# Group norms subtract the mean ahead of the root, filler matmuls change bank and place, and the hand-written order changes, in a fused convolution, attention and experts kernel

## What was changed

1. **Group norms.** `group_shift` and its tile nb are gone from the path behind the root. `xnorm` and `norm0` compute mean * 128 (in the units of the statistics) while POOL takes the root, and then apply (a - mean) * root in one instruction as before. `win` subtracts the mean before it waits for the root and multiplies after; nb, which ACT's `ynorm` still needs, is computed last. `wan` subtracts before and multiplies after the wait, and needs no third instruction.
2. **gn4.** The variance step (`gn4f`, now `residual_moments`) also writes -mean; ACT's share of `x1` adds it to the image and needs no root; DVE multiplies by the root and adds x in one instruction.
3. **Fillers.** `heat` writes into bank 6 (the contexts') and waits for the first convolution's outputs; there are six `heat` steps instead of three. Six instead of eight `warm` steps stand ahead of `gn1.0`; the total stays 16.
4. **Order.** `ORDER` is new. Moves that the text below speaks of:

| engine | before | after |
|---|---|---|
| PE | warm.0-7, gn1.0, warm.8-12, gn1.1, xnorm.0, warm.13-15, gn2.0 | warm.0-5, gn1.0, warm.6-9, xnorm.0, warm.10, 11, gn1.1, warm.12-14, gn2.0, warm.15 |
| DVE | gn1.1 before xnorm.0; gn1f.1 before gn2.0; bn.0 after norm0.0; gn2.1 before bnf.0 | xnorm.0 before gn1.1; gn2.0 before gn1f.1; bn.0 before xnorm.1; bnf.0 before gn2.1 |
| ACT | silu.0-2, ws.0-2, spr.0, silu.3 | spr.0, silu.0-2, ws.0-2, silu.3 |
| DVE | win.0, ws.3, w2.0; ws.4, ws.5, w2.1, gn3.2, gna.1 | ws.3, win.0, w2.0; w2.1, ws.4, gna.1, ws.5, gnaf.1, gn3.2 |
| POOL | gn3f.2, gnaf.1; gn4f.1, gn4f.2, gnaf.3 | gnaf.1, gn3f.2; gn4f.1, gnaf.3, gn4f.2 |
| PE | heat.0 after tok.0, heat.1 after gn4.1, heat.2 after fc.1 | heat.0 after tok.0, heat.1 before gn4.1, heat.2 after fc.0, heat.3 after s1row.0, heat.4 and 5 before t2.0 |
| ACT | xc.1, ln1.1, ln1.2, w3.3, coef.0; coef.1 ... xc.3 after fc.2 | w3.3, ln1.1, coef.0, xc.1, ln1.2; x1.3, xc.2, xc.3, coef.1 |
| DVE | coef.0, hn.1, att.0 | coef.0, att.0, hn.1, s1row.0 |
| ACT | l1.8, ln2.2; xt.2, ln2.3, l1.14 | ln2.2, l1.8; l1.14, xt.2, ln2.3 |
| PE, DVE | t2.2 after l1.21; xr.0 before d1.4; finish.0 after mix.25, finish.1 to 3 last | t2.2 after l1.17; xr.0 after d1.7; finish.0 after mix.15, finish.1 after mix.20, finish.2 after mix.29 |

```diff
-            def scale_residual(k):
-                act.wait_ge(gn4_shift_ready, k + 1)
-                r, nb = rstd(("gn4", k)), tile(f"gn4v{k}nb", P, PQ)
+            def centre_residual(k):
+                act.wait_ge(gn4_mean_ready, k + 1)
+                less = tile(f"gn4v{k}mean", P, PQ)
                 for i in range(PQ):
-                    A.activation(x1[:, k * PQ + i, :], image(k, i), ACT.Identity, bias=nb[:, i:i + 1],
-                                 scale=r[:, i:i + 1]).then_inc(x_scaled, 1)
+                    A.activation(x1[:, k * PQ + i, :], image(k, i), ACT.Identity, bias=less[:, i:i + 1]).then_inc(x_centred, 1)
...
-            def group_shift(name, n, rows=P, signal=None, unit=1.0):
+            def group_scale(name, n, rows=P):
                 t, _, _ = var_tiles[name]
                 dve.wait_ge(rstd_ready, VAR_AT[name])
-                ins = V.scalar_tensor_tensor(tile(t + "nb", rows, n), tile(t + "ms", rows, 2, n)[:, 0, :], -unit, rstd(name), ALU.mult, ALU.mult)
...
+                return rstd(name), tile(t + "ms", rows, 2, n)[:, 0, :]
+
+            def channel_means(name, n, sign):
+                t, _, _ = var_tiles[name]
+                mean = tile(t + "mean", P, n)
+                return mean, V.tensor_scalar(mean, tile(t + "ms", P, 2, n)[:, 0, :], sign * float(HALF_PIX), None, ALU.mult)
...
             def normalise_x(k):
-                r, nb = group_shift(("gn1", k), PK, unit=HALF_PIX)
+                mean, ins = channel_means(("gn1", k), PK, 1.0)
+                step(ins)
+                r, _ = group_scale(("gn1", k), PK)
                 for i in range(PK):
-                    V.tensor_scalar(xnorm[:, k * PK + i, :], xin[:, k * PK + i, :], r[:, i:i + 1], nb[:, i:i + 1],
-                                    ALU.mult, ALU.add).then_inc(xnorm_ready, 1)
+                    V.tensor_scalar(xnorm[:, k * PK + i, :], xin[:, k * PK + i, :], mean[:, i:i + 1], r[:, i:i + 1],
+                                    ALU.subtract, ALU.mult).then_inc(xnorm_ready, 1)
...
             def window_in(k):
-                r, nb = group_shift(("gn3", k), BQ, signal=gn3_shift_ready)
                 a = tile(f"win{k}", P, BQ, WIN)
-                step(V.scalar_tensor_tensor(a, tile(f"wmax{k}", P, BQ, WIN), 1.0 * WIN / PIX, each(r, P, BQ, WIN),
-                                            ALU.mult, ALU.mult))
-                V.tensor_tensor(a, a, each(nb, P, BQ, WIN), ALU.add).then_inc(stats_ready, 1)
+                mean = tile(f"gn3v{k}ms", P, 2, BQ)[:, 0, :]
+                step(V.scalar_tensor_tensor(a, tile(f"wmax{k}", P, BQ, WIN), 1.0 * WIN / PIX, each(mean, P, BQ, WIN), ALU.mult, ALU.subtract))
+                r, _ = group_scale(("gn3", k), BQ)
+                V.tensor_tensor(a, a, each(r, P, BQ, WIN), ALU.mult).then_inc(stats_ready, 1)
+                V.scalar_tensor_tensor(tile(f"gn3v{k}nb", P, BQ), mean, -1.0, r, ALU.mult, ALU.mult).then_inc(gn3_shift_ready, 1)
...
+            def residual_moments(k):
+                moments_finish(("gn4", k), PQ)
+                channel_means(("gn4", k), PQ, -1.0)[1].then_inc(gn4_mean_ready, 1)
+
             def residual1(k):
-                group_shift(("gn4", k), PQ, signal=gn4_shift_ready, unit=HALF_PIX)
+                r, _ = group_scale(("gn4", k), PQ)
                 for i in range(PQ):
-                    dve.wait_ge(x_scaled, PQ * k + i + 1)
-                    V.tensor_tensor(x1[:, k * PQ + i, :], x1[:, k * PQ + i, :], xin[:, k * PQ + i, :], ALU.add).then_inc(x1_ready, 1)
+                    dve.wait_ge(x_centred, PQ * k + i + 1)
+                    V.scalar_tensor_tensor(x1[:, k * PQ + i, :], x1[:, k * PQ + i, :], r[:, i:i + 1], xin[:, k * PQ + i, :],
+                                           ALU.mult, ALU.add).then_inc(x1_ready, 1)
...
             def keep_warm(n):
                 if n == 0:
-                    pe.wait_ge(y_ready, 8)
+                    pe.wait_ge(act0_ready, 4)
                 for _ in range(WARM):
-                    T.matmul(bank[Z1[0]][:], warm[:, 0:P], warm[:], start=True, stop=True)
+                    T.matmul(bank[CONTEXT][:], warm[:, 0:P], warm[:], start=True, stop=True)
```

More of the change, by code:

```diff
@@ L71 @@
 ORDER = [(s.split(".")[0], int(s.split(".")[1])) for s in """
[L72 to L83, removed]
@@ L84 @@
-    l2.24 l2.25 l1.26 l1.27 mix.2 mix.3 mix.4 mix.5 l2.26 l2.27 l1.28 l1.29 mix.6 mix.7 mix.8 mix.9 mix.10 mix.11 l1.30 l1.31 l2.28 l2.29
-    mix.12 mix.13 mix.14 mix.15 mix.16 mix.17 mix.18 mix.19 l2.30 l2.31 mix.20 mix.21 mix.22 mix.23 mix.24 mix.25 finish.0 mix.26 mix.27
-    mix.28 mix.29 mix.30 mix.31 finish.1 finish.2 finish.3
+    silu0.0 warm.0 warm.1 warm.2 warm.3 warm.4 warm.5 gn1.0 warm.6 gn1f.0 warm.7 warm.8 warm.9 xnorm.0 warm.10 warm.11 gn1.1 warm.12
+    warm.13 warm.14 gn2.0 silu0.1 gn1f.1 gn2f.0 warm.15 spr.0 bn.0 xnorm.1 norm0.0 conv.0 silu.0 conv.1 conv.2 conv.3 bnf.0 conv.4 gn2.1
@@ new lines @@
+    conv.5 conv.6 conv.7 gn2f.1 norm0.1 silu.1 silu.2 conv.8 ws.0 s2row.0 conv.9 conv.10 ws.1 ws.2 silu.3 gn3.0 conv.11 gn3f.0 conv.12
+    ws.3 win.0 w2.0 conv.13 conv.14 gna.0 gn3.1 gnaf.0 ynorm.0 gn3f.1 conv.15 conv.16 wan.0 w3.0 conv.17 silu.4 win.1 silu.5 gate.0 w2.1
+    ws.4 outp.0 gna.1 ws.5 gnaf.1 silu.6 gn3.2 gn4.0 wan.1 silu.7 gn3f.2 ynorm.1 ws.6 gn4f.0 win.2 w3.1 ws.7 w2.2 gn3.3 gna.2 tok.0 gn3f.3
+    x1.0 gnaf.2 gate.1 wan.2 heat.0 win.3 ynorm.2 ln1.0 gate.2 xc.0 w3.2 outp.1 ynorm.3 w2.3 heat.1 gn4.1 outp.2 gna.3 hn.0 hch.0 gn4f.1
@@ new lines @@
+    gn4.2 gnaf.3 gn4f.2 wan.3 x1.1 x1.2 fc.0 heat.2 w3.3 gate.3 tok.1 ln1.1 coef.0 score.0 att.0 xc.1 tok.2 hn.1 s1row.0 ln1.2 heat.3
+    outp.3 scan.0 hch.1 fc.1 gn4.3 cen.0 gn4f.3 ln2.0 heat.4 x1.3 xc.2 heat.5 xc.3 hn.2 coef.1 xn2.0 t2.0 score.1 att.1 tok.3 hch.2 ln1.3
+    xt.0 fc.2 d1.0 scan.1 cen.1 l1.0 l1.1 score.2 hn.3 l1.2 d1.1 l1.3 ln2.1 l2.0 d1.2 l2.1 hch.3 l1.4 coef.2 l1.5 xn2.1 d1.3 l2.2 l2.3
+    att.2 l1.6 l1.7 scan.2 fc.3 xt.1 l2.4 cen.2 d1.4 l2.5 score.3 ln2.2 l1.8 l1.9 l2.6 l2.7 coef.3 d1.5 l1.10 att.3 l1.11 l2.8 d1.6 xn2.2
@@ new lines @@
+    scan.3 l2.9 l1.12 cen.3 l1.13 d1.7 l2.10 l2.11 xr.0 l1.14 l1.15 xt.2 ln2.3 xr.1 t2.1 d1.8 l2.12 l2.13 xn2.3 l1.16 xr.2 l1.17 t2.2
+    l2.14 l2.15 l1.18 l1.19 xt.3 l2.16 d1.9 l2.17 l1.20 l1.21 xr.3 logits.0 l2.18 l2.19 l1.22 l1.23 wt.0 l2.20 l2.21 wb.0 wb.1 l1.24 l1.25
+    l2.22 l2.23 t2.3 mix.0 mix.1 l2.24 l2.25 l1.26 l1.27 mix.2 mix.3 mix.4 mix.5 mix.6 mix.7 mix.8 mix.9 l1.28 l1.29 l2.26 l2.27 mix.10
+    mix.11 mix.12 mix.13 mix.14 mix.15 l1.30 l1.31 l2.28 l2.29 finish.0 mix.16 mix.17 mix.18 mix.19 mix.20 finish.1 mix.21 l2.30 l2.31
@@ L87 @@
+    mix.22 mix.23 mix.24 mix.25 mix.26 mix.27 mix.28 mix.29 finish.2 mix.30 mix.31 finish.3
 """.split()]
@@ L553, in normalise_0 @@
             def normalise_0(k):
-                r, nb = group_shift(("gn2", k), PK, unit=HALF_PIX)
+                mean, ins = channel_means(("gn2", k), PK, 1.0)
+                step(ins)
+                r, _ = group_scale(("gn2", k), PK)
                 dve.wait_ge(pads_zeroed, k + 1)
```

24 lines of the change are left out of this document (9 added, 15 removed).

## The program it belongs to

```python
# split attention (ResNeSt) block
a = group_norm(x, 32);  a = silu(conv1x1(a))          # gn1, conv0
a = group_norm(a, 16);  a = silu(conv3x3(a, groups=4))  # gn2, conv1
y = group_norm(a, 2)                                    # gn3
w = mean over 8x8 windows of y, max over the radix
w = group_norm(silu(conv1x1(w)), 8)                     # gna
g = softmax(conv1x1(w), over the radix)                 # a gate
t = x + group_norm(conv1x1(sum over radix of y * g), 32)  # gn4, residual
# attention over the images, per pixel
H = layer_norm(t);  e = tanh(H fc + b) . score          # ln1
t = t + causal softmax average of H with weights e      # coef, att, scan
# experts
z = layer_norm(t)                                       # ln2
w = softmax(mean(z) Wr + br)
t = t + sum_e w_e (relu(bn(relu(bn(z W1_e)) W2_e)) Wo_e + bo_e)
```

## The kernel as it stood

| what | value |
|---|---|
| two timed runs | 145.55 and 147.96 us, median 146.75 |
| the profiled execution's own time | 147.81 us |
| its span (first to last instruction) | 146.0 us, so 1.81 us lie around it |
| busy share of the span | PE 83%, DVE 77%, ACT 55%, POOL 23% |
| chain that ended last, by engine | PE 43%, DVE 38%, ACT 10%, issue 4%, POOL 1% |

### Profiler output for the unedited kernel

How to read it: one execution, slowest core, us unless ns; L and a number is a source line. 1 busy time by engine, 2 the same in 40 slices (tenths; PEclk the granted TensorE clock), 3 DMA queues, 4 the chain that set the end, 5 groups by cost and what they waited for, 6 DMA issues and landing times.

```text
span 146.0 us, 2613 instructions
## 1 busy us (share of the span) xinstructions
PE 120.8 (83%) x881; PEld 53.0 (36%) x883; DVE 111.8 (77%) x383; ACT 80.8 (55%) x172; POOL 34.2 (23%) x34
## 2 busy tenths in 40 slices
PE   6988599999772248778676899999979999999991
PEld 2343223434221237245334552354334453223230
DVE  0487866575687979977997999899987439999951
ACT  4003030199649782658515667879599994656300
POOL 8022360202320650432905242104040000000000
PEclk9999869999999555999879999999999999999999
DMA  4995000000000000000000000000000000000232
GB/s 64 404 425 133 0 2 4 0 0 4 0 0 2 0 4 2 0 0 0 0 0 0 0 4 0 2 0 4 0 0 0 4 0 0 7 0 2 72 125 90
DMA packets 2813, 4.96 MB, mean 34 GB/s; under 512 B 240, under 2 KB 2416, under 8 KB 2672
## 3 DMA queue, kind: packets, MB, share of 16 engines
q1 hardware_dynamic: 2656, 4.60, 8.8%
q10 hardware_dynamic: 144, 0.20, 1.0%
HBM read 3.75 MB, written 1.05 MB: 33 GB/s over the span
## 4 chain that ended last, share of the span: by engine, by line
PE 43%; DVE 38%; ACT 10%; issue 4%; POOL 1%; DVEq 0%; ACTq 0%; POOLq 0%
PE bank L1025 10%; PE bank L874 8%; PE bank L1013 6%; PE bank L1000 5%; PE bank L822 4%; DVE ctxs L712 4%; PE bank L835 4%; DVE h L745 3%; ACT more L374 3%; DVE hn L673 3%; ACT y L366 3%; DVE x L661 2%; DVE ctxs L700 2%; DVE s_ln1sq L667 2%; DVE y L651 2%
## 5 line engine op out<-in xcount | busy, mean ns | idle before, releaser
L1000 PE MATMUL bank<-xs,f1s 64*64 64x512 f32 x128 | 19.5, 605 | 1.4 <-ACT h L447 1.1
L1013 PE MATMUL bank<-h,f2s 64*64 64x512 f32 x128 | 18.7, 606 | 0.0
L874 PE MATMUL bank<-pad,w 32*64 32x512 f32 x288 | 18.3, 604 | 0.0
L447 ACT ACTIVATE h<-bank,s_bnb 128x512 f32<-128x512 f32 x22 | 14.4, 687 | 3.5 <-PE bank L1000 3.5
L359 ACT ACTIVATE act<-bank,par 128x512 f32<-128x512 f32 x4 | 2.7, 687 | 15.4 <-PE bank L835 15.3
L822 PE MATMUL bank<-warm 128*128 128x512 bf16 x32 | 10.1, 482 | 1.3 <-POOL warm L333 1.3
L366 ACT ACTIVATE y<-bank,par 128x512 f32<-128x512 f32 x8 | 5.0, 682 | 8.8 <-PE bank L874 8.8
L1000 PEld LDWEIGHTS bank<-xs,f1s 64*64 64x64 f32 x128 | 5.3, 131 | 10.5 <-issue 4.7
L874 PEld LDWEIGHTS bank<-pad,w 32*64 32x64 f32 x288 | 5.9, 134 | 8.2 <-issue 7.5
L1013 PEld LDWEIGHTS bank<-h,f2s 64*64 64x64 f32 x128 | 5.3, 131 | 6.5 <-issue 4.8
L745 DVE TENSOR_SCALAR h<-bank,s_bnb 128x512 f32<-128x512 f32 x10 | 7.5, 746 | 0.2
(11 more groups left out here) (297 smaller groups left out, 259.3 us busy)
## 6 DMA issues: line engine op xcount, KB each, us to landing
par<-params SPq DMA_DIRECT2D x1, 1516.0 KB, 7.7
xin<-x SPq DMA_DIRECT2D x4, 256.0 KB, 4.4
out<-act SPq DMA_DIRECT2D x4, 256.0 KB, 2.1
row_par<-row_params SPq DMA_DIRECT2D x4, 160.0 KB, 8.3
w<-conv_w SPq DMA_DIRECT2D x1, 288.0 KB, 4.9
par<-params ACTq DMA_DIRECT2D x1, 193.5 KB, 3.7
```

The costliest lines, as they stand in the source:

```text
L447: A.activation(h1[n % 4][:], bank[Z1[h]][:], ACT.Relu, bias=tile("bnb", P, 3 * EP)[:, col:col + 1]).then_inc(h1_ready, 1)
L874: ins = T.matmul(bank[CONV1[k][2 * j + h]][at:at + C, :], w1[rows, tap, :], pad[rows, b:b + 2, dy:dy + S, dx:dx + S], start=(tap == 0), st ...
L1000: ins = T.matmul(bank[Z1[h]][to, :], f1s[own, e, to], xs[own, k], start=True, stop=True)
L1013: ins = T.matmul(bank[Z2[h]][at:at + C, :], f2s[rows, h, e, :], h1[n % 4][rows, :], start=True, stop=True)
```

## Timing with the edit

Run time went down by 3.3%.

The changed kernel takes **142.43 us** (median of 11 runs, 141.65 to 144.39) against 147.88 for the kernel before on the same chip (median of 10, 145.55 to 149.36): a ratio of 0.967 with a 95% interval of 0.961 to 0.973, so it is faster. The profiled execution took 141.92, with a span of 140.1; the one before took 147.81, with 146.0. One fact is needed to read these numbers: the executions of either kernel lie in two groups, before at 145.3 to 145.7 (14 of 61 over all comparisons) and 147.1 to 150.3, after at 141.7 to 142.9 (7 of 11) and 144.1 to 144.4, so the medians above and the two profiles compare an upper group with a lower one, and between the lower groups (145.5 and 142.3) the gain is 3.2.

What follows compares the result with a forecast made beforehand. The prediction took waits through PE fillers, norms and ACT's copies, then DVE from 42 to about 106 us, then PE as the bound. From 147.81, 0.9 + 1.3 + 3.1 - 0.3 = 5.0 gave 142.8 us, range 140.8 to 146.0.

Steps and rivals of the forecast that it cites:

- the start: Fillers, gn1, gn2 and first convolutions: earlier products and perhaps a full PE clock gain 0.9 us, bounds 0.3 and 1.4.
- the copies: ACT's eight spread copies move into its idle time before the first silu: 1.3 us gained, from 0.7 to 2.34.
- the DVE stage: From gate.0's product to xn2.0: DVE's waits for ACT and some instructions go, net 3.1 us, bounds 1.0 and 3.9.
- the experts: Reordered work at the end: ln2.2 ahead of l1.8 delays ACT, 0.3 us lost, bounds 1.0 lost and 0.75 gained.
- I take the middle, 0.9: Second conv0 pair at the start: choice between 0.5 gained at the low clock and 1.6, less 0.2, at full.
- T + 11.7: Predicted start of gate.0's product, in us after silu.0 starts (T); it was T + 13.05 before.
- convolution to 10.8: Step before gate.0's product: after a 0.2 multiply, the convolution was to end 10.8 us after silu.0 starts.
- rival 2: The end keeps its date: PE or ACT idles in the experts, 2.5 of 5.0 us lost, 145.3; chance 0.14.
- rival 1: ACT's centring stands behind other work and DVE still waits before the residual; 2.2 of 2.8 return, 145.0; chance 0.14.
- c: The changes from gate.0's product to xn2.0, chiefly DVE no longer waiting for ACT before the residual: net 3.1 us.
- rival 3: Slower: granted clock stays at 0.50 in the experts; six us of such work give 148.8; chance 0.08.
- rival 4: Subtraction does not run under the root, as POOL holds DVE; 2.4 us lost, 145.2; chance 0.06.

Runs made afterwards that it cites:

- code_alone: The changed group norms, with the fillers' new bank, in the order of the kernel before; ratio 0.988 to the kernel before (0.958 to 1.017).
- before_again: The unchanged kernel before, profiled a second time; the profiled run took 147.57 us, no ratio was timed.
- code_heat: The changed group norms in the old order plus four filler steps, two ahead of outp.3 and two ahead of gn4.3; ratio 0.994 to the kernel before.
- window_undone: The changed kernel with the norms of win and wan as before, shift first, then scale; ratio 0.977 to the kernel before.
- no_filler: The changed kernel without warm.15, the two filler matmuls ahead of the second conv0 pair; ratio 0.971 to the kernel before.
- spread_back: The changed kernel with ACT's eight spread copies back between ws.2 and silu.3; ratio 0.983 to the kernel before.

## Review

### Why the prediction was right, and where it was not

The time, 142.8 predicted and 142.43 measured, came out close, and so did two of the four terms; one term was far off, and one explanation holds only under a condition that I had not stated. Part of the closeness is luck. The sum was made against the profiled execution, and there the gain was 5.89, not 5.0: the start gave 1.17 more than its term, the copies 0.46 less, the DVE stage 0.08 more, and the experts took 0.20 less. The measured median lies 0.51 above the changed kernel's profiled execution, and that brings it nearer to the forecast.

**The start, predicted 0.9, measured 2.07: mis-sized.** Of the 2.07, 0.29 is the earlier arrival of x (4.60 against 4.89). The step that failed is "I take the middle, 0.9": the pair ran at the full clock (1.99, not 3.40), and the first convolution started at 17.96. Its own branch for the full clock said 18.4; but for x's 0.29 this is 0.15 off. What the text did not see is that the kernel before does not always start as its profile did. xnorm.0 starts 4.10 after x in the changed kernel and 5.22 in the profile of the kernel before, but 4.49 in before_again. There the sixteen fillers took 4.95 instead of 6.36, and DVE's idle time before gn1.0's product was 0.56 already, not 1.31:

```profile
1.31 4.95 PE L822 MATMUL bank<-warm 128*128 128x512 bf16 x16 [1.31 <-POOL warm L333]
...
7.17 0.17 DVE L531 TENSOR_REDUCE s_gn1v0ms<-bank 128x4 f32<-128x8 f32 x1 [0.56 <-PE bank L814]
```

From x to the first convolution it is 13.36 in the changed kernel, 13.33 in code_alone and 13.29 in before_again, against 15.14 in the profile of the kernel before. So against an execution of the old start that goes well the new start gains nothing; the gain is that of quicker fillers and of the full clock, which the old start sometimes has too. What the new start may give is the certainty of it. With the old start the pair took 3.40 and 3.52 where the sixteen fillers had been slow (6.36 and 6.27 in code_heat), and 1.98 where they had been quick (4.95, and 5.25 in code_alone). With the new start twelve slow fillers (5.30 in window_undone) still left it at 1.98, and the same 5.30 without warm.15 (no_filler) gave 2.90. That points to warm.15, but one pair of profiles does not show it, and whether every execution of the changed kernel has the full clock there stays open.

**The spread copies, predicted 1.3, measured 0.84: mis-sized.** The mechanism is as described: nearly the whole 2.34 (2.03 by spread_back) left the path. But gate.0's product came at T + 12.21, not T + 11.7. The step that failed is "convolution to 10.8": `wan.0` is ready at T + 10.76 (37.52), but PE is in two convolution steps from 36.16, and wan.0's product starts at T + 11.30:

```profile
36.16 1.97 PE L882 MATMUL bank<-pad,w 32*64 32x512 f32 x32
...
37.35 0.17 DVE L644 TENSOR_TENSOR s_wan<-s_wan,s_gnav0r 64x16 f32<-64x16 f32 x1 [0.44 <-POOL s_gnav0r L331]
...
38.06 0.40 PE L822 MATMUL bank<-s_wan,w3d 65*128 65x16 f32 x2
```

With the copies back, the stretch is even 1.19 longer than before (14.24 against 13.05), so the rest of the change costs something here; which move does is not shown. Part of the 0.84, 0.44, is not the copies' but that of `win` and `wan` (window_undone), which this term left out.

**The DVE stage, predicted 3.1, measured 3.18: right in sum, not in each part.** By the table 2.73 of the 3.18 are idle time (5.64 to 2.91) and 0.45 busy time. The waits before the residual went from 2.8 to nothing. But gn4 is worth 3.60, not 2.8: with it undone, waits of 0.49 before ln2's sum and 0.23 before gate.3 follow when x1 is late, and the clock is lower. The windows are worth 0.40 here, not 0.6. And the product with the sum was costed at nothing by a sum that goes in a circle: the rate was drawn from a 128x64 of this operation to the 128x256 of the addition itself, so it could only give the addition's time. It takes 0.48 where the addition takes 0.425 (477 to 482 against 425 ns by the groups). The two of a pair overlap, so a pair takes 0.88 instead of 0.81, and the four pairs cost 0.28, the 0.3 that the text had named for "slower by a tenth":

```profile
L668 DVE SCALAR_TENSOR_TENSOR x<-x,s_gn4v0r,xin 128x256 f32<-128x256 f32 x2 | 0.9, 482 | 0.0
```

The sentence "ACT's two instructions run under the root, so DVE no longer waits for them" is true of this order only. code_alone has the same instructions, and DVE waits 1.06 at x1.1 and x1.2. I had taken code and order as gains that add; they need each other: 0.73 and -0.98 apart, 3.18 together, against the first profile of the kernel before.

**The experts, predicted -0.3, measured -0.10: right within its bounds.** Which of the moves there cost or gave is not shown. From xn2.0 to the last finish the time is 62.15 to 62.39 in eleven of the fourteen profiles; the three longer ones, 62.67 to 63.13, are those with the lowest clock from 75 to 81 us (0.50 to 0.78). So what is gained before xn2.0 comes out at the end unshortened (rival 2 is out), and PE, which takes the chain at 82.86, is the bound behind it.

**The rivals.** ACT late (rival 1) did not happen, but code_alone is what it looks like: most of c gone. The low clock in the experts (rival 3) did not come to the changed kernel's profile (1.00 from 57 to 87 us); before_again had 0.50 to 81 us and 0.87 to 87, and its end stretch is 0.98 longer. The subtraction held by POOL (rival 4) is out: `wan`'s took 0.16 under a root, and gate.1's product, begun 0.10 after a root, 1.23, as the one at 41.80 in the earlier trace rows had with no root beside it. The root, which began first, took 1.00 and was not held either. The Trainium skill ("SBUF — State Buffer", section "Who interferes with whom") has a VectorE instruction with two SBUF inputs and a GpSimd instruction that reads SBUF exclude each other, so that the second waits for the first; for these two pairs the measurement says otherwise, and it decides. The other half, a root that starts second, was counted at nothing, since a root would start ahead of the next large product. Not all did: gn3.3's root, begun 0.15 after x1.0's product (49.64), took 1.20, where the others of 128x4 took 1.00 or 1.01 in the changed kernel.
